# A new timetable for the order of gathers, blocks and attention jobs in a graph and attention layer

### Which function is being tuned?

```python
# layer 1, on xn = layernorm(x): for each node the first 25 neighbours by index
scores = jnp.where(adj != 0, -arange(N), -inf)
vals, idx = jax.lax.top_k(scores, 25)
feats = where(valid, xn[idx], -inf)              # gather of 25 rows of 128
agg = feats.max(axis=2)                          # max with 0 where degree <= 25
x = x + relu(concat([xn, agg]) @ W + b)
# layer 2, on layernorm(x): 4 heads of 32 channels, 4 query sets (experts) a head
sx = einsum(x, hl_w) + hl_b;  q, k, v = sx @ wq, sx @ wk, sx @ wv
att = softmax(q k^T * sqrt(32) + causal)         # over 1024 keys
out = where(sx == 0, 0, att @ v)
gs = softmax(out @ gate_w + gate_b)              # mixes the 4 experts
hn = layernorm(sum_e(out_e * gs_e) + resid)      # resid: sx of batch n, head n
# then a small feed-forward network, a layernorm, a gate over the heads
x = x + result
```

### What was edited?

The time of a gather is no longer a straight line in its number. It is computed tile by tile, from the gather before, from the emptying of its buffer and, from the ninth tile on, from the turning of the block that held the same place in the ring. Gathers, the chain of a block and its jobs are laid out in one loop; from the third block on a block's chain begins no earlier than 18 us ahead of the last query of the block two before. The imagined cost of a score column goes from 0.00335 to 0.0038 us. The ranking of a tile is laid at 8 us after the gather 15 tiles before it, and the first 16 at steps of 10.6 us; before they were spread evenly up to the third last gather, after 15 at 13.5 us (the first three at 10.6).

```diff
@@ -87,69 +87,86 @@
     def at(tau, *stage):
         TIMES.append((tau, len(TIMES), stage))
 
-    GATHER, GATHER0 = 31.3, 25.0
-    gathered = lambda g: GATHER0 + GATHER * (g + 1)
-    COL_US = 0.00335
+
+
+    GATHER, COL_US = 31.3, 0.0038
+    SPREAD = 1.6
+    ROW = 7.5
     RANK = 2 * ROUNDS + 2
     AGG = 5
-
-    AHEAD = IDX - 1
-    rank_time = [8 + 10.6 * min(g, 2) + 13.5 * max(0, min(g, AHEAD) - 2) for g in range(TILES)]
-    for g in range(AHEAD + 1, TILES):
-        rank_time[g] = rank_time[AHEAD] + (gathered(TILES - 3) - 8 - rank_time[AHEAD]) * (g - AHEAD) / (TILES - 1 - AHEAD)
-    at(46, "setup", 0)
-    for g in range(TILES):
-        step = 1.15 if g < 3 else 1.4 if g < AHEAD else 3.2
-        at(max(0.0, rank_time[g - 2] + 1.3) if g >= 2 else 0.1 * g, "adj_load", g)
-        for s in range(RANK):
-            at(rank_time[g] + step * s, "rank", g, s)
-        at(gathered(g - 1), "gather", g)
-        for s, d in enumerate((3, 5.5, 7.2, 8.4, 9.4)):
-            at(gathered(g) + d, "agg", g, s)
-    for b in range(B):
-        t0 = gathered(T * b - 1) - (25 if b else 20)
-        for d, name in ((-8 if b else -6, "pre_load"), (0, "pre_stat"), (5, "pre_rstd"), (6, "pre_nm"),
-                        (7, "pre_norm"), (10, "pre_store")):
-            at(t0 + d, name, b)
-
-    start, end, ready, loaded, maxima = {}, {}, {}, {}, {}
-    SPREAD = 1.6
-    ROW = 7.5
-    for f, (b, lo, hi) in enumerate(BLOCKS):
-        a = gathered(T * b + hi - 1) + 10.5
+    AGG_AT = (3, 5.5, 7.2, 8.4, 9.4)
+    start, end, ready, loaded, maxima, asked, turned = {}, {}, {}, {}, {}, {}, {}
+    gathered = {-1: 25.0}
+    block_of = {T * b + t: f for f, (b, lo, hi) in enumerate(BLOCKS) for t in range(lo, hi)}
+
+    def gather_up_to(last):
+        for g in range(len(gathered) - 1, last + 1):
+            done = max(gathered[g - 1], gathered.get(g - 2, 0) + AGG_AT[-1] + 0.6 if g >= 2 else 0) + GATHER
+            if g >= 8:
+
+                done = max(done, turned[block_of[g - 8]] - AGG_AT[-1] + 0.6)
+            gathered[g] = done
+            at(done - GATHER, "gather", g)
+            for s, d in enumerate(AGG_AT):
+                at(done + d, "agg", g, s)
+
+    def block_chain(f):
+        b, lo, hi = BLOCKS[f]
+        gather_up_to(T * b + hi - 1)
 
         chain = (("row_load", -12, -12), ("xn_t", -6, -6), ("xn_c", -5.6, -5.2), ("agg_t", 0.3, 2.5), ("agg_c", 0.8, 3.1),
                  ("gnn", 2, 5), ("x2", 2.6, 5.7), ("x2_store", 4, 8), ("stat", 4, 7.5), ("rstd", 5.5, 10), ("nm", 6.5, 11.5),
                  ("norm", 7, 12.5), ("xn2_t", 8.5, 17), ("xn2_c", 9, 17.7), ("sx", 10.5, 20), ("sx_c", 11, 20.7),
                  ("sx_lo", 13, 23.5), ("sx_store", 13.5, 25), ("v", 13, 24), ("v_c", 13.5, 24.7))
+        a = gathered[T * b + hi - 1] + 10.5
+        if f >= 2:
+
+            a = max(a, asked[JOB[f - 2, NH - 1]] - 18)
+        turned[f] = a + 2.5
         for name, *d in chain:
             at(a + d[min(b, 1)], name, f)
         ready[f] = a + (14, 26)[min(b, 1)]
+
     q, load = 0, 0
     for j, (f, n) in enumerate(JOBS):
-        if True:
-            q = max(ready[f], start.get(j - 2, 0) - 6, q + 2)
-            for d, name in ((0, "q"), (0.5, "q_hi"), (2, "q_lo"), (3.2, "q_store")):
-                at(q + d, name, j)
-            load = max(q + 7, end.get(j - 3, 0) + 0.3, load)
-            at(load, "qk_load", j)
-            units = MAXU[max_from[j]:max_from[j + 1]]
-            need = sum(k * cols * 0.00125 + 0.3 for _, _, _, k, cols, _ in units)
-            loaded[j] = load + 8
-            maxima[j] = max(maxima.get(j - 1, 0), loaded[j]) + 1.15 * need
-            start[j] = max(end.get(j - 1, 0), maxima[j] + ROW)
-            at(start[j] - ROW + 0.8, "row_t", j)
-            at(start[j] - ROW + 1.4, "row_c", j)
-            at(start[j] - ROW + 2.0, "row_in", j)
-            at(max(start.get(j - 1, 0) + 4, ready[f] + 4), "rep_load", j)
-            t = start[j]
-            for g in range(group_from[j], group_from[j + 1]):
-                for u in range(unit_from[g], unit_from[g + 1]):
-                    at(t, "score", u)
-                    t += COL_US * EXPU[u][2] * EXPU[u][3]
-                at(t + 1.7, "pv", g)
-            end[j] = t
-            at(t + 3, "out_o", j)
+        if n == 0:
+            block_chain(f)
+        q = max(ready[f], start.get(j - 2, 0) - 6, q + 2)
+        asked[j] = q
+        for d, name in ((0, "q"), (0.5, "q_hi"), (2, "q_lo"), (3.2, "q_store")):
+            at(q + d, name, j)
+        load = max(q + 7, end.get(j - 3, 0) + 0.3, load)
+        at(load, "qk_load", j)
+        units = MAXU[max_from[j]:max_from[j + 1]]
+        need = sum(k * cols * 0.00125 + 0.3 for _, _, _, k, cols, _ in units)
+        loaded[j] = load + 8
+        maxima[j] = max(maxima.get(j - 1, 0), loaded[j]) + 1.15 * need
+        start[j] = max(end.get(j - 1, 0), maxima[j] + ROW)
+        at(start[j] - ROW + 0.8, "row_t", j)
+        at(start[j] - ROW + 1.4, "row_c", j)
+        at(start[j] - ROW + 2.0, "row_in", j)
+        at(max(start.get(j - 1, 0) + 4, ready[f] + 4), "rep_load", j)
+        t = start[j]
+        for g in range(group_from[j], group_from[j + 1]):
+            for u in range(unit_from[g], unit_from[g + 1]):
+                at(t, "score", u)
+                t += COL_US * EXPU[u][2] * EXPU[u][3]
+            at(t + 1.7, "pv", g)
+        end[j] = t
+        at(t + 3, "out_o", j)
+
+    rank_time = [max(8 + 10.6 * g, gathered[g - IDX + 1] + 8 if g >= IDX else 0) for g in range(TILES)]
+    at(46, "setup", 0)
+    for g in range(TILES):
+        step = 1.15 if rank_time[g] == 8 + 10.6 * g else 3.2
+        at(max(0.0, rank_time[g - 2] + 1.3) if g >= 2 else 0.1 * g, "adj_load", g)
+        for s in range(RANK):
+            at(rank_time[g] + step * s, "rank", g, s)
+    for b in range(B):
+        t0 = gathered[T * b - 1] - (25 if b else 20)
+        for d, name in ((-8 if b else -6, "pre_load"), (0, "pre_stat"), (5, "pre_rstd"), (6, "pre_nm"),
+                        (7, "pre_norm"), (10, "pre_store")):
+            at(t0 + d, name, b)
     mixed_at = {}
     for f in range(NB):
         t = end[JOB[f, NH - 1]]
```

### What does the profiler show before the change?

The page is one execution under the profiler, slowest core; times in us unless marked ns, Lnnn a source line. Parts: engine busy times, 40 slices in busy tenths (PEclk is TensorE's granted clock), DMA queues, the critical chain, the costliest instruction groups (busy, mean ns, idle before and its releaser), DMA issues.

```text
span 2681.9 us, 33854 instructions
## 1 busy us (share of the span) xinstructions
PE 2006.7 (75%) x10791; PEld 1018.4 (38%) x10860; DVE 1872.2 (70%) x2739; ACT 1688.0 (63%) x3928; POOL 1636.3 (61%) x1632
## 2 busy tenths in 40 slices
PE   0027667775888788878888788787888888888885
PEld 0014334342444344434444444344444444444442
DVE  8868687667677677857677587867777687745542
ACT  0016456664776667756676678666777677777872
POOL 7777777777777677675655657765766666600000
PEclk9986668785888789878887789888888798899996
DMA  4467564656665556555554556656655556532210
GB/s 111 88 128 155 110 132 86 131 118 146 124 140 122 122 123 136 133 113 116 126 127 96 122 124 140 124 123 125 130 117 136 112 122 126 99 93 62 70 35 20
DMA packets 203208, 305.80 MB, mean 114 GB/s; under 512 B 44596, under 2 KB 103416, under 8 KB 203032
## 3 DMA queue, kind: packets, MB, share of 16 engines
q0 software_dynamic: 51200, 104.96, 27.3%
q1 hardware_dynamic: 151832, 198.68, 26.2%
HBM read 239.48 MB, written 62.95 MB: 113 GB/s over the span
## 4 chain that ended last, share of the span: by engine, by line
PE 36%; DVE 24%; ACT 13%; issue 11%; POOL 10%; DMA 5%; SPq 1%; another core or an unknown queue 0%; ACTq 0%; DVEq 0%; POOLq 0%
POOL fetched L554 10%; DVE mx L1066 8%; PE PVO L874 7%; PE MX L831 6%; ACT MX L665 6%; PE G L858 5%; DVE fetched L1024 4%; PE PVO L771 3%; ACT probs L654 3%; DVE top L1012 3%; DVE score L1014 3%; PE G L816 2%; DMA k_st<-sx_cols 2%; PE MX L838 1%; DMA q_cols<-q_hl 1%
## 5 line engine op out<-in xcount | busy, mean ns | idle before, releaser
L554 POOL DMA_INDIRECT fetched<-table,index x1600 | 1623.4, 1015 | 704.1 <-issue 479.1
L1066 DVE TENSOR_REDUCE mx<-MX 128x1 fp32r<-128x896 f32 (+6 forms) x704 | 721.4, 1026 | 458.0 <-PE MX L838 430.4
L654 ACT ACTIVATE probs<-G 128x512 f32<-128x512 f32 (+1 forms) x1216 | 682.1, 578 | 416.2 <-PE G L861 220.4
L665 ACT ACTIVATE MX<-MX,mx 128x128 f32<-128x128 f32 (+7 forms) x1024 | 736.5, 724 | 227.9 <-DVE mx L1066 225.3
L831 PE MATMUL MX<-k_st,q_st 96*128 96x512 f32 (+3 forms) x1536 | 546.4, 444 | 195.7 <-ACT MX L665 165.8
L858 PE MATMUL G<-q_st,k_st 97*128 97x512 f32 (+3 forms) x1536 | 621.6, 453 | 91.8 <-ACT probs L654 17.2
L771 PE MATMUL PVO<-still 128*128 128x256 bf16 x1440 | 433.3, 301 | 25.9 <-DMA k_st<-sx_cols 23.9
L874 PE MATMUL PVO<-probs,v_sb 128*32 128x512 f32 (+3 forms) x3072 | 387.5, 581 | 30.0 <-ACT probs L654 22.5
L831 PEld LDWEIGHTS MX<-k_st,q_st 96*128 96x128 f32 x1536 | 287.2, 225 | 291.3 <-ACT MX L665 230.5
L858 PEld LDWEIGHTS G<-q_st,k_st 97*128 97x128 f32 x1536 | 299.4, 214 | 156.0 <-ACT probs L654 30.3
L771 PEld LDWEIGHTS PVO<-still 128*128 128x128 bf16 x1440 | 150.8, 105 | 430.0 <-issue 391.1
(11 more groups left out here) (150 smaller groups left out, 1520.1 us busy)
## 6 DMA issues: line engine op xcount, KB each, us to landing
q_st<-q_cols SPq DMA_DIRECT2D x192, 256.0 KB
adj_t<-in_adj SPq DMA_DIRECT2D x64, 512.0 KB
q_cols<-q_hl SPq DMA_DIRECT2D x64, 512.0 KB
fetched<-table,index POOLq DMA_INDIRECT x1600
rep<-sx_cols SPq DMA_DIRECT2D x256, 64.0 KB
k_st<-sx_cols SPq DMA_DIRECT2D x192, 64.0 KB
sx_cols<-sx_hl SPq DMA_DIRECT2D x16, 512.0 KB, 4.1
xa<-in_x SPq DMA_DIRECT2D x8, 512.0 KB, 6.2
```

The source lines that it names most:

```text
L554: pool.indirect_dma_start(fetched[k % 2][:, r, :], None, table[k // T][:, :], bass.IndirectOffsetOnAxis(ap=index[:, k % IDX, r:r + 1], axi ...
L654: act.activation(probs[k % NP][:, 0:ne * w], gbank("score", k)[:, 0:ne * w], ACT.Exp)\
L665: last = act.activation(MX[k % 2][:, base:base + n_cols], MX[k % 2][:, base:base + n_cols], ACT.Exp, bias=mx[j % 2][:, e, t:t + 1].bitcast ...
L1066: dve.tensor_reduce(mx[j % 2][:, e0:e0 + ne, t], src, AX.X, ALU.max, negate=True).then_inc(mx_dve, 1)
```

### How fast was the old version?

| | |
|---|---|
| Time, median of 3 runs | 2683.26 us (2670.07 to 2686.22) |
| Time of the profiled execution | 2683.74 us |
| Span of its profile | 2681.9 us |
| TensorE (PE) busy | 2006.7 us, 75% |
| VectorE (DVE) busy | 1872.2 us, 70% |
| ScalarE (ACT) busy | 1688.0 us, 63% |
| GpSimd (POOL) busy | 1636.3 us, 61% |
| Last gather begins | 2340.7 us |
| DVE waits for the scores of the maxima (L838) | 430.4 us, 332 times |
| POOL waits for the maxima of the gathered rows (L1032) | 134.3 us, 24 times |
| POOL waits for the indices of a ranking (L1006) | 29.6 us, 4 times |

### Faster or slower?

Change in run time: +1.7%.

The changed kernel takes 2729.12 us (median of 4 runs, 2716.13 to 2734.47), against 2676.66 us for the kernel before in runs taken beside it. The ratio of the runs is 1.0173, with a 95% interval from 1.0137 to 1.0209 (the two medians divided give 1.0196): slower, where faster was forecast.

A forecast was written before the change was run, and what follows sets the result against it. The prediction took the lock step between gathers, blocks and attention on in-order engines as the bound. Of up to 120 us over six batches it counted 45 us: 2683 - 45 = 2638 us, range 2565 to 2715 us.

The forecast's parts named there:

- only the order changes, and no instruction: Whole kernel: the change alters no instruction, only the order in which each engine meets its work; no size given.
- the gathers will run ahead: Gathers: they run ahead as far as buffers allow, so a batch's second block should be ready when attention asks.
- a batch of eight attention jobs takes 285 us in place of 304.8 us: Each batch: paced by attention alone it was estimated at 285 us, against 304.8 us on average between key loads.
- 45 us in all: Whole kernel: gain counted out of up to 120 us over six batches, as VectorE's rankings come denser and TensorE's queue stays.
- The 20 us: Each batch: the estimate of 285 us lies 20 us under today's 304.8 us.
- an allowance for rankings and maxima of 23 us a batch: Each batch: rankings and maxima of the gathers, added to 262 us of attention to give 285 us.
- 262 us for a batch of attention alone: Stretch after the last key load: six jobs take 225.6 us without gathers and rankings, so eight such would take 262 us.
- The chain of before passing through the loading of keys once in a batch: Chain of waits: passes once a batch through loading keys of a block's first job, 304.8 us apart on average.
- the strongest way to the other side: VectorE: 15 rankings in the first 167 us delay attention's maxima, seven batches lose 6 us each, 2725 us; slower chance 0.23.
- the stretch behind the last job does not change: End of the kernel: the drain after the last job stays as it was; no gain or loss counted.

### Why was the prediction wrong?

The main cause of the slowdown is the imagined cost of a score column, 0.0038 us in place of 0.00335. With it put back and all else of the change kept, the kernel took 2661.26 us, 0.9868 of the kernel before in runs beside it (median 2692.11 us); with it, 1.0173. With the rankings at their old times it costs as well: 1.0093. Nothing in the kernel runs by that number; it lays attention thinner in the lists. The rankings are the smaller part, and their effect turns with the column: with the old column the new ones gain 1.3%, with the new column they lose 0.8%, and with a lead of 6 tiles in place of 15 at the new column the kernel took 1.0026 of before.

The column acts in two ways, and either alone costs most of the 3.1% that it costs with the new rankings. One is the ratio of gathers to attention. With the column back and the gather shortened from 31.3 to 27.6 us, so that the ratio is that of the change, the kernel took 1.0152 of before, 2.9% over the one with the column back. (In that kernel, as in the changed one, the chains of some blocks are also held back.) The other is how the work of attention is mixed. A sign of it is the number of exponentials that stand eight or more in a row in ScalarE's list with no maximum among them: 317 before, 443 in the change. With the column and the ratio back, but the maxima of a job pulled away from the scores of the job before (447 such exponentials), it took 1.0101 of before, 2.4% over. Together they cost 3.1% and not 5.3%, so the 3.1% does not divide into two shares. That poor mixing within attention costs less where the gathers already hold the path is a guess that fits; no run shows it.

Point by point:

- Said: only the order changes, and no instruction. Not quite. Before each group of scores or maxima TensorE multiplies by zeros if a job's sum of values is open just then, so the order sets how often: 1474 times after, 1440 before, 13.3 us more of busy time. This is not the main cause: the kernel with the gather at 27.6 us does so 1436 times and lost 2.9% against the one with the column back, which has 1440. In the kernel with maxima and scores pulled apart it is 1480 times, and there the share of the zeros in the 2.4% stays open. Lines of before, after and the one with the gather at 27.6 us:

```profile
L771 PE MATMUL PVO<-still 128*128 128x256 bf16 x1440 | 433.3, 301 | 25.9 <-DMA k_st<-sx_cols 23.9
...
L788 PE MATMUL PVO<-still 128*128 128x256 bf16 x1474 | 446.6, 303 | 1.1 <-DMA k_st<-sx_cols 1.1
...
L788 PE MATMUL PVO<-still 128*128 128x256 bf16 x1436 | 430.2, 300 | 2.1 <-issue 0.2
```

- Said: the gathers will run ahead. They did. The last one begins at 2218.0 us in place of 2340.7 us, 123 us earlier. But the new way of computing their times is not why: in the list no wait for a buffer or a block ever delays a gather, so all 64 have the imagined times of before. With the column put back the last gather began at 2319.6 us, 21 us earlier than before.
- Said: with its second block ready in time, a batch of eight attention jobs takes 285 us in place of 304.8 us; 45 us in all were counted as the gain. **This step failed.** Outputs up to the last gather came (2206.7 - 283.8)/49 = 39.2 us apart, against (2313.0 - 252.2)/53 = 38.9 us before; 285 us a batch would be 35.6. Even with the column put back they came (2294.5 - 277.1)/53 = 38.1 us apart, 6 to 7 us less a batch and not 20. The 20 us came from an allowance for rankings and maxima of 23 us a batch that no row gave, on top of 262 us for a batch of attention alone. Those 262 us count six jobs in the 225.6 us behind the last loading of keys, but eight outputs begin there, since two jobs before them were still under way: the second of these is put out at 2446.1 us, 184.5 us ahead of the last of all. The figure is not far off, partly by luck: in after the eight jobs of the seventh batch of the job list stand almost whole behind the gathers, and their outputs took from 2206.7 to 2479.6 us, 272.9 us. (Two of the four distances between loads are 301.8 and 299.4 us by the rows, 0.1 us off; nothing hangs on it.) The chain of before passing through the loading of keys once in a batch showed that this load is on the path, not that its absence would be worth 20 us. In after it is the gathers that have 47.2% of the path from 350 to 1200 us, where before they had 17.2%.
- Left out: what the new column does to the lists. The diff shows it, and its arithmetic needed no run: 280 us of attention beside 250 us of gathers. Fewer jobs are then laid beside the gathers, four by the list and four by the trace (50 in place of 54). The time after the last gather grew from 341.2 to 511.5 us, by 170 us, and that is 48 us more than the 123 us that the gathers gained. Left alone, attention takes (2678.2 - 2206.7)/14 = 33.7 us a job. That is only 4.4 us less than the 38.1 us of a job beside gathers and rankings with the column back, so what is put off is paid to the greater part: four jobs at 33.7 us are 135 us, more than the 123 us gained.
- Said, as the strongest way to the other side: dense early rankings keep VectorE busy, 2725 us. The time is near, the cause is not the main one. The mechanism is real at the start: 20 rankings are done at 271.6 us where 16 were before, and the fourth output begins at 335.8 us in place of 296.8 us. But with the column back the same rankings gave a kernel 1.3% faster than before, although its fourth output still came at 319.8 us, and with only the rankings put back the kernel took 1.0093 of before, so they account for 0.8% of the 1.7%. That this comes as 6 us in each of seven batches, no run shows.
- Said: the stretch behind the last job does not change. From the begin of the last output to the end are 51.3 us in both profiles.

The outputs of before from the last loading of keys on, and the eight of after just named:

```profile
L1073 DVE SCALAR_TENSOR_TENSOR o_t<-rep,PVO x8: 677/679/689, 2434.4 to 2630.6; 128x512 f32<-128x512 f32 x8
```

```profile
L1090 DVE SCALAR_TENSOR_TENSOR o_t<-rep,PVO x8: 654/678/687, 2269.8 to 2479.6; 128x512 f32<-128x512 f32 x8
```

The index writes of after and before, up to 272 us, show the early rankings:

```profile
L1023 DVE TENSOR_SCALAR index<-top x20: 148/180/182, 18.3 to 271.6; 128x32 uint32<-128x32 f32 x20
```

```profile
L1006 DVE TENSOR_SCALAR index<-top x16: 168/181/377, 18.3 to 255.2; 128x32 uint32<-128x32 f32 x16
```

The Trainium skill, page "Perfetto Trace Analysis", section "Optimization Strategy", says that a kernel whose most contended engine changes over time can gain by interleaving its regimes. The traces fit this from the other side: with the gather at 27.6 us as with the whole change, four jobs moved out of the stretch with gathers into the stretch without, and both kernels lost. In that stretch of after, from 2230 to 2679 us, GpSimd is idle and VectorE is busy for 207.06 of 449 us. Columns: length, then busy time and count of PE, PEld, DVE, ACT and POOL, granted clock, DMA share, GB/s.

```profile
2230.00:2679.00 449.00, 394.47 (x2259) 197.88 (x2260) 207.06 (x286) 337.31 (x764) 0.00 (x0) 0.89 0.21 59
```

What stays open: what the hold on blocks costs or gives by itself, since it acts in every changed kernel here with 50 jobs out at the last gather and in none with 54, and no run leaves it out; how the rankings turn from a gain to a loss with the new column; and why the kernel with gather and column both longer (35.5 and 0.0038 us) took 1.0377 of before, when mending its mixing brought only 0.8% back.

### What carries over to other kernels?

Where the order of in-order engines comes from a timetable, its durations act only against each other, fixed offsets included, so a "truer" duration for one kind of work moves all others against it. Lengthening gather and column together did not help either (1.0377 of before). Before such a change, count in the lists what stands ahead of the last piece of the shorter stream: that number (54 or 50 jobs) agreed here with the trace, before and after, and told where the time would go. It is not enough by itself, as three kernels with 54 jobs were slower than before as well (1.0101, 1.0291 and 1.0377). And try two changes to one timetable apart: here one was a gain of 1.3% by itself and hid behind the other.

### What did the runs show that was not expected?

The gathers have a floor. In the five kernels with 50 jobs out at the last gather, with 27.6 or 31.3 us imagined for a gather, the last one began between 2188 and 2218 us; busy time and issue in after are (1616.2 + 482.3)/64 = 32.8 us a tile (32.9 in before), and nothing in the lists made them faster.

A gather's record ends before its data are there: VectorE waited 64.3 us in 14 places for landings in after, and 89.2 us in 17 where the gather was set to 27.6 us. The Trainium skill, page "Perfetto Trace Analysis", section "DMA Instruction — SWDGE (GPSIMD)", says that the end shown for such a DMA is that of writing its descriptors and not that of moving the data; these waits agree.

The mean granted clock of TensorE, as a share of the higher of its two levels (1.2 and 2.4 GHz), differs from order to order and from one execution to the next. With the column put back it was 0.860 to 0.868 in four executions, above all 13 of the kernel before that ran beside them (0.835 to 0.859). With maxima and scores pulled apart at the old column it was 0.829 to 0.860 in six, and the time went with it, from 2725.6 us at 0.829 to 2692.79 us at 0.860. So part of the differences goes with the clock. At 0.860 the kernel with the column put back took 2668.67 us, 0.9913 of the median of before beside it, and the one pulled apart 2692.79 us, 1.0051: at the same clock 1.4% of the 2.4% is left, from one execution of each. In the same way, before took 2679.74 us at 0.859, only 0.4% more than those 2668.67 us, so much of the gain of 1.3% may go with the clock. How the order moves the clock, no run shows.
